# A transformer block with modulated layer norms: x1 turned to tokens by a transposing DMA, one stage deeper

### What is the reference?

```python
mod = (silu(c) @ wmod).reshape(8, 6, 1, -1)
sa, ca, ga, sb, cb, gb = (mod[:, i] for i in range(6))
ga = (2 * (ga >= 0) - 1) * maximum(abs(ga), 0.25)        # gb likewise
h = layernorm(x) * (1 + ca) + sa
q, v = h @ Wq.T, h @ Wv.T
state = decay_scan(v, decay)                              # along the tokens
y = layernorm(q * state) * gamma + beta
x = x + ga * ((y * silu(h @ Wg.T)) @ Wo.T)                # "x1" in the kernel
h = layernorm(x) * (1 + cb) + sb                          # "m" in the kernel
y = square(relu(h @ W_fc.T)) @ W_proj.T
# five steps: mem = 0.9 * mem + y - (mem > 1); spikes += (mem > 1)
x = x + gb * spikes / 5
```

### What was edited?

The attention output, its residual x1 and the gated product move to a stage of their own, O, one tile ahead of the m statistics, and the stages ahead of it by one tile as well. For tiles 2 to 15 x1 goes the way that y goes: ScalarE and GpSimd copy its two planes of 16 bits, a DMA writes them to memory, a transposing DMA fetches them in the buffer that y uses, and the m statistics read it in the next slot. TensorE turns x1 only for tiles 0 and 1, and turns the last tile's y and m no longer, but y of tile 2. The first slot is written out by hand, with the stages of one more tile in it. Orders within a slot change too: hidden chunk 6 comes ahead of the first two projections and chunk 7 right behind them; on VectorE the m statistics and the residual stand ahead of three count passes, and the y statistics ahead of the scaling of h.

```diff
-        S, X, A, B, E = 4, 3, 2, 1, -1
+        S, X, A, O, B, E = 5, 4, 3, 2, 1, -1
...
+            def x1_to_memory(t):
+                n = t - OUT_FIRST
+                wait(sp, x1_tok_in, 16 * n)
+                sp.wait_ge(x1_planes_ready, H * n + H)
+                sp.dma_start(x1_planes.rearrange("(k p j) t -> p k (j t)", k=H, j=2),
+                             planes.rearrange("p h j t -> p h (j t)")).then_inc(x1_planes_out, 16)
+            def x1_to_tokens(t):
+                n = t - OUT_FIRST
+                sp.wait_ge(stats_ready["y"], min(t + 2, NT))
+                sp.wait_ge(stats_ready["m"], t)
+                sp.wait_ge(x1_planes_out, 16 * n + 16)
+                sp.dma_start_transpose(y_tok.rearrange("p c d -> p c d").bitcast(U16), x1_planes)\
+                    .then_inc(x1_tok_in, 16)
...
+            def x1_upper_plane(s):            # GpSimd, between low(s, 2) and low(s, 3)
+                planes_free(pool, "x1", s + O)
+                pool.wait_ge(x1_ready, s + O + 1)
+                nc.gpsimd.tensor_copy(plane(1), x1_bits((s + O) % RING, 1)).then_inc(x1_planes_ready, 1)
...
+            def x1_to_planes(s):              # ScalarE, between hidden(s, 3) and hidden(s, 4)
+                planes_free(act, "x1", s + O)
+                act.wait_ge(x1_ready, s + O + 1)
+                nc.scalar.activation(plane(0), x1_bits((s + O) % RING, 0), ACT.Copy).then_inc(x1_planes_ready, 1)
...
# VectorE, slot
                 if live(s, A):
                     wait(dve, z_lo_ready, s + O + 1)
                     q_times_state(s, p)
-                if live(s, E):
-                    spike_pass(s, 2)
-                    spike_pass(s, 3)
                 if live(s, B):
-                    attn_residual(s, p)
-                if live(s, E):
-                    spike_pass(s, 4)
-                if live(s, B):
-                    stats_of("m", s, p)
+                    stats_of("m", s)
                     stats_settled("m", s)
                     moments_of("m")
+                if live(s, O):
+                    attn_residual(s, p)
+                if live(s, E) and s > 1:
+                    spike_pass(s, 2)
                 if live(s, E):
+                    spike_pass(s, 3)
+                    spike_pass(s, 4)
                     last_residual(s, p)
                 if live(s, X):
                     centre("x", s, p, 0)
                     centre("x", s, p, 1)
+                if live(s, A):
+                    stats_of("y", s)
+                if live(s, X):
                     scale("x", s, 0)
                     scale("x", s, 1)
-                if live(s, S):
-                    stats_of("x", s, p)
-                if live(s, A):
-                    stats_of("y", s, p)
...
# TensorE, slot
                 if live(s, 0):
-                    for k in range(4 if starts(s) else 3, 5):
+                    for k in range(ahead, 5):
                         hidden(s, q, k)
-                if live(s, B):
-                    x1_to_tokens(s, p)
                 if live(s, A):
                     wait(pe, y_ready, s + A + 1)
                     gates(s, p)
                 if live(s, 0):
-                    hidden(s, q, 5)
...
+                    for k in range(max(ahead, 5), 7 if live(s, A) else F):
+                        hidden(s, q, k)
                     project(s, 0)
                     project(s, 1)
-                    hidden(s, q, 6)
-                    project(s, 2)
-                    hidden(s, q, 7)
-                    project(s, 3)
...
+                    if live(s, A):
+                        hidden(s, q, 7)
+                    for k in range(2, F):
                         project(s, k)
```

More of the change, by code:

```diff
@@ L211, in slots @@
         def slots(engine, slot):
-            for s in range(0, NT - E):
+            for s in range(1, NT - E):
                 slot(s, s % RING)
-        FIRST = {"x": 2, "y": 2, "m": 1}
+        FIRST = {"x": 2, "y": 3, "m": 1}
+        OUT_FIRST = 2
         TILE = {"x": X, "m": B, "y": A}
@@ L228, in adaln_block @@
         BACK = {("x", 0): (1, pair[1]), ("x", 1): (2, pair[1]), ("y", 0): (3, pair[1]), ("m", 0): (4, pair[1]),
-                ("y", 1): (5, drive), ("y", NT - 1): (6, pair[1]), ("m", NT - 1): (7, pair[1])}
+                ("y", 1): (5, drive), ("y", 2): (6, drive)}
         def before(s):
-            return isinstance(s, int) and s < 0
+            return s < -1
         def goes_back(k, s):
-            return isinstance(s, int) and (k, s + TILE[k]) in BACK
-        def starts(s):
-            return isinstance(s, int) and s == 0
+            return (k, s + TILE[k]) in BACK
         def ends(s):
-            return isinstance(s, int) and s == NT - 1
+            return s == NT - 1
         def q_sums(s):
-            return fc_ps if before(s) else pair[0] if starts(s) else pair[1]
+            return fc_ps if before(s) else pair[0] if s == -1 else pair[1]
         def g_sums(s):
@@ L257, in o_sums, with x1_tokens @@
             return pair[1] if before(s) else pair[0]
-        def x1_tokens(s):
-            return pair[1] if before(s) else pair[0]
+        def x1_tokens(t):
+            return pair[1] if t == 0 else pair[0]
         def y_tokens(s):
-            return pair[1] if isinstance(s, int) and s == -2 else drive if before(s) else pair[0]
+            return pair[1] if s == -3 else drive
         mod_sums = [pair[0], drive, fc_ps]
@@ L285, in y_bits, with x1_bits, planes_free @@
             return y[:, :, :].bitcast(U16).rearrange("q h (p c j) -> q j h c p", c=C, j=2)[:, j, :, :, :]
+        def x1_bits(r, j):
+            return x1[:, r, :, :].bitcast(U16).rearrange("q h (p c j) -> q j h c p", c=C, j=2)[:, j, :, :, :]
+        def planes_free(engine, k, t):
+            if k == "y":
+                wait(engine, planes_out, 16 * (t - FIRST["y"]))
+                wait(engine, x1_planes_out, 16 * (t - 1 - OUT_FIRST))
+            else:
+                wait(engine, planes_out, 16 * (min(t + 2, NT) - FIRST["y"]))
+                wait(engine, x1_planes_out, 16 * (t - OUT_FIRST))
+        x1_planes = nc.dram_tensor("x1_planes", [2 * D, T], U16, kind="Internal").ap()
         y_planes = nc.dram_tensor("y_planes", [2 * D, T], U16, kind="Internal").ap()
@@ L326, in planes_to_tokens @@
                 wait(sp, stats_ready["y"], t)
+                wait(sp, stats_ready["m"], t - 1)
                 sp.wait_ge(planes_out, 16 * n + 16)
@@ L364, in _, with first_slot @@
             statistics_in("x", 2)
+            def first_slot():
+                sp.wait_ge(h_lo_ready, 3)
+                load_tokens(4, 0)
+                load_h(3)
+                sp.wait_ge(x1_ready, 1)
+                load_channels(2, 0)
+                statistics_out("x", 3)
+                statistics_in("x", 3)
+                statistics_out("m", 1)
+                statistics_in("m", 1)
+                statistics_out("x", 4)
+                sp.wait_ge(h_lo_ready, 4)
+                load_tokens(5, 1)
+                load_h(4)
+                sp.wait_ge(x1_ready, 2)
+                load_channels(3, 1)
+                statistics_in("x", 4)
+                planes_to_memory(3)
+                planes_to_tokens(3)
+                x1_to_memory(2)
+                statistics_out("y", 3)
+                statistics_in("y", 3)
+                x1_to_tokens(2)
+                statistics_out("x", 5)
+                sp.wait_ge(h_lo_ready, 5)
+                statistics_in("x", 5)
             def slot(s, p):
@@ L371, in slot @@
                     wait(sp, h_lo_ready, s + X)
-                elif live(s, B + 1):
-                    wait(sp, x1_ready, s + B)
+                elif live(s, O + 1):
+                    wait(sp, x1_ready, s + O)
                 if live(s, S):
@@ L377, in slot @@
                     load_h(s + X)
[L378 to L385, removed]
+                if live(s, O + 1):
+                    wait(sp, x1_ready, s + O)
+                    load_channels(s + O + 1, (p + O + 1) % 2)
+                if live(s, A):
                     planes_to_memory(s + A)
+                if live(s, B):
+                    statistics_out("m", s + B)
+                if live(s, A):
                     planes_to_tokens(s + A)
-                if live(s, B) and not goes_back("m", s):
-                    statistics_out("m", s + B)
-                if live(s, B) and not goes_back("m", s):
+                if live(s, B):
                     statistics_in("m", s + B)
-                if live(s, A) and not goes_back("y", s):
+                if live(s, O):
+                    x1_to_memory(s + O)
+                if live(s, A):
                     statistics_out("y", s + A)
@@ L431, in upper_plane, with first_slot @@
             def upper_plane(s):
-                wait(pool, planes_out, 16 * (s + A - FIRST["y"]))
+                planes_free(pool, "y", s + A)
                 wait(pool, y_ready, s + A + 1)
```

(246 more changed lines are left out.)

149 lines of the change are left out of this document (72 added, 77 removed).

### What does the profiler show before the change?

The page is one execution under the profiler, slowest core; times in us unless marked ns, Lnnn a source line. Parts: engine busy times, 40 slices in busy tenths (PEclk is TensorE's granted clock), DMA queues, the critical chain, the costliest instruction groups (busy, mean ns, idle before and its releaser), DMA issues.

```text
span 600.8 us, 7345 instructions
## 1 busy us (share of the span) xinstructions
PE 585.7 (97%) x2585; PEld 470.5 (78%) x2585; DVE 512.2 (85%) x858; ACT 396.9 (66%) x563; POOL 313.2 (52%) x245
## 2 busy tenths in 40 slices
PE   8989999999999999999999999999999999999995
PEld 7866777888888888788888887788888878888873
DVE  5688679999898998989898996989999898857366
ACT  4343858767666776767677685677767677567470
POOL 2573745727374573746457474745736373443350
PEclk8989999999999999999999999999999999999998
DMA  8423443353543544464354434434444534020000
GB/s 342 161 93 106 106 96 151 90 191 106 181 108 103 175 109 169 106 201 103 101 179 103 158 106 167 119 102 182 102 172 106 175 94 118 2 71 0 36 35 35
DMA packets 58420, 73.00 MB, mean 122 GB/s; under 512 B 40464, under 2 KB 40464, under 8 KB 58128
## 3 DMA queue, kind: packets, MB, share of 16 engines
q1 hardware_dynamic: 58096, 71.75, 38.8%
q10 hardware_dynamic: 288, 0.79, 0.3%
HBM read 50.34 MB, written 15.37 MB: 109 GB/s over the span
## 4 chain that ended last, share of the span: by engine, by line
PE 78%; DVE 12%; DMA 4%; POOL 2%; issue 2%; ACT 1%; SPq 0%; DVEq 0%; ACTq 0%
PE drive L1073 26%; PE fc_ps L1035 24%; PE pair L1035 22%; PE pair L1042 3%; DVE spikes L795 1%; DMA hidden_f<-w_mod 1%; DVE state L803 1%; DVE z_lo L848 1%; DVE by_token L784 1%; PE pair L1053 1%; DMA rows_y<-stat_rows_y 1%; DMA rows_m<-stat_rows_m 1%; PE fc_ps L1190 1%; DVE stats_y L738 1%; POOL var_eps_y L419 1%
## 5 line engine op out<-in xcount | busy, mean ns | idle before, releaser
L428 POOL TENSOR_TENSOR sq_lo<-hidden_f,sq_hi 128x512 fp32r<-128x512 f32 x111 | 184.9, 1673 | 171.4 <-ACT sq_hi L551 171.4
L540 ACT ACTIVATE hidden_f<-fc_ps 128x512 f32<-128x512 f32 x128 | 75.2, 588 | 43.5 <-PE fc_ps L1035 43.1
L1073 PE MATMUL drive<-sq_hi,proj_hi 128*128 128x512 f32 x256 | 101.9, 398 | 1.8 <-POOL sq_lo L428 1.1
L1035 PE MATMUL fc_ps<-m_hi,fc_hi 128*128 128x512 f32 x256 | 101.7, 397 | 0.5 <-ACT hidden_f L540 0.5
L1073 PE MATMUL drive<-sq_lo,proj_hi 128*128 128x512 f32 x256 | 101.5, 397 | 0.0
L1035 PE MATMUL fc_ps<-m_hi,fc_lo 128*128 128x512 f32 x256 | 101.5, 397 | 0.0
L1073 PE MATMUL drive<-sq_hi,proj_lo 128*128 128x512 f32 x256 | 101.5, 396 | 0.0
L551 ACT ACTIVATE sq_hi<-hidden_f 128x512 fp32r<-128x512 f32 x128 | 80.6, 630 | 3.7 <-DVE hidden_f L867 0.2
L1035 PE MATMUL fc_ps<-m_lo,fc_hi 128*128 128x512 f32 x256 | 80.9, 397 | 0.0
L547 ACT ACTIVATE hidden_f<-hidden_f 128x512 f32<-128x512 f32 x124 | 78.3, 633 | 3.9
L1035 PE MATMUL pair<-h_hi,qvg_hi 128*128 128x512 f32 x176 | 71.4, 405 | 0.5 <-DVE state L803 0.4
(11 more groups left out here) (126 smaller groups left out, 1056.6 us busy)
## 6 DMA issues: line engine op xcount, KB each, us to landing
xt<-x_tok SPq DMA_DIRECT2D x16, 512.0 KB, 5.3
xc<-x_ch SPq DMA_DIRECT2D x16, 512.0 KB, 6.9
out_ch<-x SPq DMA_DIRECT2D x15, 512.0 KB, 6.1
h<-x_ch SPq DMA_DIRECT2D x14, 512.0 KB, 6.1
rows_x<-stat_rows_x SPq DMA_DIRECT2D x14, 512.0 KB, 4.3
rows_m<-stat_rows_m SPq DMA_DIRECT2D x14, 512.0 KB, 4.1
y_planes<-by_token SPq DMA_DIRECT2D x13, 512.0 KB, 2.8
rows_y<-stat_rows_y SPq DMA_DIRECT2D x13, 512.0 KB, 4.4
```

Source lines behind the costliest of these rows:

```text
L428: nc.gpsimd.tensor_tensor(sq_lo[:, k, :], sq[:, k % SQ, :], sq_hi[:, k, :].bitcast(F32), ALU.subtract).then_inc(sq_lo_ready, 1)
L540: nc.scalar.activation(relu[:, k % RELU, :], half(fc_ps, k % 2), ACT.Relu).then_inc(relu_ready, 1)
L1035: last = nc.tensor.matmul(out, w[:, columns:columns + P], x, start=i == 0, stop=i == n - 1)
L1073: last = nc.tensor.matmul(half(drive, j), w[:, k, j * P:(j + 1) * P], x[:, k, :], start=k == 0 and i == 0, stop=k == F - 1 and i == 2)
```

### What were the times without the change?

| | |
|---|---|
| median of 3 runs | 602.54 us |
| profiled execution | 602.58 us, span 600.8 us |
| TensorE matmul (PE) | 585.7 us busy, 97% |
| VectorE (DVE) | 512.2 us, 85% |
| ScalarE (ACT) | 396.9 us, 66% |
| GpSimd (POOL) | 313.2 us, 52% |
| chain that ended last | PE 78%, DVE 12%, DMA 4% |
| granted TensorE clock, mean | 0.992 of full speed |

### What was predicted before the run?

TensorE was taken to set the pace before, giving 588 us if nothing else stood in the way. With stalls, first slot and last slots, 602.5 + 6 + 4 - 4 made about 608 us, range 592 to 620.

### Did it help?

The edit cost 8.1% of the run time.

The changed kernel takes 652.97 us (647.04 to 656.71, 4 runs) against 603.11 for the kernel before (601.15 to 606.74, 4 runs): a ratio of 1.081, 95% interval 1.071 to 1.091. It is about 50 us slower, and above the range of 592 to 620. The profiled executions have spans of 649.1 and 600.8 us.

What follows compares the result with a forecast made beforehand.

Steps and rivals of the forecast that it cites:

- the right side: Whole kernel: the change makes it slower, chance 0.58; within half a per cent 0.15, faster 0.27.
- the relu 2 to 3 us too late: Ahead of hidden chunk 7: chunk 5's relu ends near 217.6 to 218, so TensorE waits 2 to 3 us.
- took 1 to 1.5 us off: In each slot: a longer slot lets VectorE start count passes closer to its start, giving back about 1 to 1.5 us.
- 1 to 2 had been forecast: Twelve slots with all stages: a 1 to 2 us stall each against 0.97 us saved, net 6 us lost in all.
- The first slots: First slot: one more tile's attention, some 40 us of VectorE work for 38 of TensorE's, loses 3 to 4 us.
- The last slots: Last slots, which scale no h: they win about 4 us with the turn-backs.
- The saving of 14.5 us: TensorE's queue: x1's transposes for 14 of 16 tiles and one group of turn-backs go, 14.5 us in all.
- The strongest way to the other side: VectorE starts each slot early enough for chunk 5's relu; most of 14.5 us won, about 592 us; faster had chance 0.27.

### Why the prediction had the right side and a size far too small

- The main cause of the 50 us is a wait of TensorE's that two changed orders make together. TensorE's hidden chunk 7 cannot start before ScalarE's relu of chunk 5, and it now stands behind two projections instead of three. ScalarE does this relu behind h, and VectorE takes the statistics of y ahead of the scaling of h, so h waits for y's round trip through memory (copy 2.07 us, out 2.76 us, transposed back 4.84 us). In eleven full slots TensorE waited 2.3 to 3.3 us there, 29.3 us together. With chunk 5's relu alone put ahead of h the kernel took 624.3 us instead of 653.0, and the kernel before with only these two orders took 640.0 us beside 608.2. The two don't weigh the same: with chunks 6 and 7 alone put back it took 631.6 us, with the statistics of y alone put back behind the scaling 647.0 us, since VectorE's own work between TensorE's attention output and the scaled h (10.6 us) is then the chain, and nearly as long. Both put back at once wasn't tried.

- The prediction named this wait and gave its raw length right: the relu 2 to 3 us too late. It then took 1 to 1.5 us off, since a longer slot would let VectorE start earlier. That step failed. The chain to the relu starts at the same slot's products on TensorE (chunk 2 and the queries, at 271.3 us), takes 18.3 us, and TensorE's own work between them is 15.5 us. When TensorE is later, the chain starts later by as much, so nothing is given back: the wait in the slot looked at was 2.84 us, where 1 to 2 had been forecast. That a later start gives nothing back is read from the chain in the trace; no run tested it apart. The sum counted 18 us of such waits (1.5 in twelve slots), and they were 29.3.

- The clock had no term in the sum, and cost 19.2 us, the largest part of the 45 us by which 608 fell short. The profile before shows a granted clock of 1.00 in every stretch from 52 to 570 us, and the prediction kept it there though it forecast waits of microseconds. At the end of 7 of the 11 waits the granted clock was 0.72 to 0.74 over 6 us, 1.7 us lost each time and 12 us together; behind two longer waits, of 7.2 us in the first slots and 3.5 us in the last ones, another 1.8 and 2.9 us were lost; in the slot looked at, products that start 0.234 us apart at 2.4 GHz started 0.43 us apart. These are the two levels of 1.2 and 2.4 GHz. The Trainium skill, page "TensorE: Matmul & The Clock Gate", section "Part 1: The HAM clock gate (the "warmup" mystery)", says that an idle engine falls back to the lower one. The trace agrees behind seven of the eleven waits, and behind the other four the clock stayed at the higher one.

- The first slots were to lose 3 to 4 us through too much work on VectorE. The waits for a relu there were 7.2 and 1.8 us, and another chain made the larger one: the statistics of y at the end of the long first slot, their rows out to memory (2.70 us) and back (4.75 us), the normalised y, and then a relu that stands behind y on ScalarE. The place was right, the size less than half of the 9.0 us, and the reason was another.

- The last slots were to win 4 us. They won the transposes, but waited 3.5 and 1.2 us: in the last slot with an attention output ScalarE copies x1's plane ahead of chunk 4's relu, while TensorE produces x1 only behind chunk 5, and ScalarE stood idle for 4.1 us with relus behind it.

- The saving of 14.5 us of TensorE's queue was real, since the difference of the busy times adds up with it: 4.7 us more is 19.2 for the clock less 14.5. Without the main wait it still did not show: a full slot took 34.8 to 36.2 us with chunk 5's relu put ahead, against 34.7 to 34.9 in most slots before. There the slot is a closed loop of 34.9 us through VectorE and y's round trip. Taking 1.2 us per slot of VectorE's work away gave 7.3 us of the time; how the rest divides between the transfers and the hand-offs is open.

- The strongest way to the other side, that VectorE would start so early that the relu is in time, could not come about, as the relu hung on y's round trip and not on VectorE's start.

### What carries over to other kernels?

When two instructions of an in-order engine are swapped, write down what each of them waits for and who waits behind it: the second inherits the first one's wait. Here a reordering put 10 us of memory round trip ahead of a relay of three engines (VectorE, ScalarE, TensorE) that had been free of it. A chain that starts and ends on the busiest engine within one slot keeps its lateness however long the slot becomes, so compare its length with that engine's work between the two ends before believing that slack will build up. And when TensorE is to have waits of some 2 us, give the clock a term of its own: here 12 us were lost to it behind 29.3 us of waits ahead of chunk 7. Shortening such waits need not bring it back: with the statistics of y put behind the scaling of h the waits ahead of chunk 7 were 1.9 to 2.2 us instead of 2.3 to 3.3, and the clock still fell behind seven of eleven.

### What did the runs show of the hardware?

The granted clock fell after waits of 2.43 to 2.97 us in seven slots, and did not after waits of 2.28, 2.49, 2.55 and 3.29 us in four others of the same execution. With the statistics of y put behind the scaling of h it fell after waits of 1.93, 1.97, 1.98, 2.04, 2.08, 2.12 and 2.21 us, and did not after four of 2.12 to 2.14. So the length of one wait does not decide it.

An operation of VectorE on h with two inputs in SBUF took 684 ns on the mean in the kernel before. It took 1430 ns on the mean in the changed kernel, where GpSimd's copy of x1's plane and the low parts that the copy pushes back run at the same time, and 684 ns again without that copy. The Trainium skill, page "SBUF — State Buffer", section "SBUF: two separate sides", tells of a port pair that either VectorE, in an operation with two such inputs, or a GpSimd operation that reads SBUF holds for a whole instruction while the other is kept out; these numbers agree.

The transposing transfer of x1 took 6.7 us to land on the median and that of y 4.4 us, though both turn the same number of bytes; x1's is issued behind a store and shares the stretch with it. That wasn't tried apart.
